# Attention and a mixture of experts on one core: another order of output, choice and down products in the expert stage

### What is the reference?

```python
x = x + tanh(g_xattn) * attention(layernorm(x), ctx, ctx)      # 16 heads, alibi bias
xf = layernorm(x)
p = softmax(xf @ gate_w.T)
# choice on p + gate_b: the two best of 4 groups of experts, then the two best experts in them
combine = (one_hot(idx, E) * weights[..., None]).sum(1)         # [tokens, 16], two entries a row
h = silu(xf @ We1 + be1) * (xf @ We3 + be3)                     # for each expert, 64 columns
y = einsum('te,ted->td', combine, h @ We2 + be2)
z = (silu(xf @ ws1 + bs1) * (xf @ ws3 + bs3)) @ ws2 + bs2       # shared expert, 128 columns
x = x + tanh(g_ffn) * (y + z)
```

### Which lines change?

SyncE sends the first output before group 2's weights. The pieces 4 to 6 of the second choice run one a chunk, piece 7 together with piece 6 at t = 20, one chunk later than before. The transposes of the weights of groups 2 and 3 stand at t = 21 and 22, not at 20 and 21. The down products of groups 0 and 1 keep their places; from group 2 on they run two chunks later (none at t = 23 and 24), and the third output goes from t = 32 to t = 34.

```diff
-LAG = 5
+LAG = 7
 DRAIN = 4
-WEIGHTS_AT = (5, 6, 20, 21)
-OUT_AT = (15, 23, 32)
-DOWNS = (0,) * 4 + (1,) * 6 + (2, 4, 6, 8)
+WEIGHTS_AT = (5, 6, 21, 22)
+OUT_AT = (15, 23, 34)
+DOWNS = (0,) * 4 + (1,) * 6 + (2, 4, 6, 8) + tuple(range(10, 19)) + (18,)
@@
             send_weights(0)
             send_weights(1)
+            send_out(0)
             send_weights(2)
-            send_out(0)
             send_weights(3)
@@
-                if 14 <= t < 18:
+                if 14 <= t < 21:
                     choose(1, t - 14)
-                if t in (18, 19):
-                    choose(1, 2 * t - 32)
-                    choose(1, 2 * t - 31)
+                if t == 20:
+                    choose(1, 7)
                 if t - 1 in OUT_AT:
                     finish(OUT_AT.index(t - 1))
```

### What does the profiler show before the change?

One profiled execution on the slowest core, in us unless ns is written; L12 is line 12 of the kernel. 1 busy time (PEld: TensorE's weight loads), 2 busy tenths in 40 slices (PEclk: granted clock), 3 DMA queues, 4 the chain that ended last, 5 costly groups with the idle time before them and its releaser, 6 DMA issues.

```text
span 235.9 us, 6341 instructions
## 1 busy us (share of the span) xinstructions
PE 212.9 (90%) x2411; PEld 141.3 (60%) x2413; DVE 170.9 (72%) x416; ACT 141.5 (60%) x224; POOL 115.4 (49%) x185
## 2 busy tenths in 40 slices
PE   8668799999999999998988999999999698899992
PEld 2235566666676666666665667776666365566651
DVE  6997799999999899998899597633699822333421
ACT  3225799889878798788697683842732262234211
POOL 1674356577766576755212200178745005855540
PEclk9999999999999999999999999999999999999998
DMA  6990000000000000000000000395910049596001
GB/s 193 268 264 12 4 0 7 6 3 3 4 0 3 3 3 4 0 4 4 3 3 0 3 3 0 89 232 139 232 35 0 0 97 224 133 227 134 19 26 44
DMA packets 17097, 14.30 MB, mean 61 GB/s; under 512 B 5018, under 2 KB 12781, under 8 KB 17069
## 3 DMA queue, kind: packets, MB, share of 16 engines
q1 hardware_dynamic: 16774, 13.48, 24.3%
q10 hardware_dynamic: 294, 0.44, 0.5%
HBM read 12.73 MB, written 1.18 MB: 59 GB/s over the span
## 4 chain that ended last, share of the span: by engine, by line
PE 48%; DVE 31%; issue 7%; DMA 5%; ACT 4%; SPq 1%; POOL 1%; DVEq 0%; ACTq 0%; POOLq 0%
DVE negmax L631 14%; PE bank_av L1408 5%; PE bank_st L1408 4%; PE bank_av L1235 4%; DMA cb<-combine_scratch 3%; PE bank_s L1167 3%; PE bank_t L1385 3%; PE bank_t L1180 3%; PE bank_t L1387 2%; PE bank_t L1386 2%; PE bank_t L1208 2%; PE bank_s L1385 2%; PE bank_s L1387 2%; PE bank_s L1386 2%; DVE q2T L624 2%
## 5 line engine op out<-in xcount | busy, mean ns | idle before, releaser
L631 DVE TENSOR_REDUCE negmax<-bank_s 128x6 f32<-128x768 f32 x64 | 60.8, 950 | 5.9 <-PE bank_s L1196 5.1
L1026 ACT ACTIVATE prob<-bank_st 128x768 f32<-128x768 f32 x64 | 52.1, 814 | 11.5 <-PE bank_st L1224 10.1
L557 POOL TENSOR_TENSOR hid<-u,cb 128x512 f32<-128x512 f32 x32 | 40.6, 1282 | 37.4 <-DMA cb<-combine_scratch 19.8
L1020 ACT COPY qkT<-bank_t 128x1024 bf16<-128x1024 bf16 x32 | 32.3, 1008 | 7.1 <-PE bank_t L1180 7.1
L1167 PE MATMUL bank_s<-maskb 64*128 64x128 bf16 x256 | 18.4, 219 | 11.2 <-DVE negmax L631 9.5
L951 DVE SCALAR_TENSOR_TENSOR u<-bank_t,bcol,s 128x512 f32<-128x512 f32 x18 | 13.5, 749 | 20.6 <-ACT s L1110 17.6
L1110 ACT ACTIVATE s<-bank_t,bcol 128x512 f32<-128x512 f32 x18 | 12.4, 687 | 24.7 <-PE bank_t L1387 24.7
L476 POOL TENSOR_SCALAR qcat<-negmax 128x8 bf16<-128x8 f32 x28 | 6.5, 234 | 35.8 <-DVE negmax L638 35.8
L1167 PEld LDWEIGHTS bank_s<-maskb 64*128 64x128 bf16 x256 | 8.3, 94 | 25.4 <-issue 23.0
L1110 ACT ACTIVATE s<-bank_s,bcol 128x512 f32<-128x512 f32 x17 | 11.7, 687 | 18.9 <-PE bank_s L1387 18.8
L951 DVE SCALAR_TENSOR_TENSOR u<-bank_s,bcol,s 128x512 f32<-128x512 f32 x17 | 12.7, 748 | 13.1 <-ACT s L1110 7.5
(11 more groups left out here) (184 smaller groups left out, 528.1 us busy)
## 6 DMA issues: line engine op xcount, KB each, us to landing
cb<-combine_scratch SPq DMA_DIRECT2D x32, 256.0 KB, 5.8
w<-We_in SPq DMA_DIRECT2D x3, 512.0 KB, 3.9
y_out<-w SPq DMA_DIRECT2D x4, 256.0 KB, 4.6
xs<-x_in SPq DMA_DIRECT2D x1, 896.0 KB, 7.0
cs<-ctx_in SPq DMA_DIRECT2D x1, 896.0 KB, 9.7
maskf<-masks_in ACTq DMA_DIRECT2D x1, 320.0 KB, 4.0
w<-ws_in SPq DMA_DIRECT2D x3, 64.0 KB, 3.7
xs<-x_in SPq DMA_DIRECT2D x1, 128.0 KB, 3.0
```

The source lines that it names most:

```text
L557: g.tensor_tensor(hid[:, r % H_BUFS, :], u[:, c % U_BUFS, :], cb[:, part % CB_BUFS, r % CB_STEP, :], ALU.mult).then_inc(hid_done, 1)
L631: v.tensor_reduce(negmax[:, j % 2, 2 * a:2 * a + 2, :], bank_s[:, :, 0:3 * P].rearrange("p h (n s) -> p h n s", s=P), AX_X, ALU.max, negat ...
L1020: s.copy(qkT[:, j, :, :], ps_t).then_inc(qk_ready, 1)
L1026: s.activation(prob[:, j % 2, 2 * a:2 * a + 2, :], bank_st[:, :, 0:3 * P], ACT.Exp).then_inc(exp_done, 1)
```

### How long did it take before?

| what | value |
| --- | --- |
| time, median of 3 (lowest to highest) | 237.38 us (236.98 to 238.61) |
| the profiled execution: time, span | 237.65 us, 235.9 us |
| TensorE matmul busy | 212.9 us (90%) |
| VectorE busy | 170.9 us (72%) |
| ScalarE busy | 141.5 us (60%) |
| GpSimd busy | 115.4 us (49%) |
| TensorE matmul busy from 180 to 190 us | 8.01 us |
| from 190 to 200 us | 9.35 us |
| from 200 to 210 us | 8.96 us |
| from 210 to 220 us | 10.00 us |

### What was predicted before the run?

TensorE was taken to bound the last 60 us except at three waits. Gains of 1.2 + 1.3 + 0.3 = 2.8 us gave 234.6 us, range 233.6 to 236.0 us.

### Did it help?

Faster: a run takes 1.3% less time than it did.

The changed kernel takes 234.31 us (median of four executions, 234.07 to 235.11) against 237.22 us before (236.98 to 238.61): a ratio of 0.9871, 95% interval 0.9836 to 0.9906. In a second comparison it took 233.65 us against 237.12 us (ratio 0.9844, 0.9804 to 0.9885). All ratios leave out two slow executions, one of 239.5 us of the kernel with the choice as before and one of 689.74 us of the kernel with the down products as before.

A forecast was written before the change was run, and what follows sets the result against it.

The forecast's parts named there:

- the three waits: In the last 60 us, the only places where TensorE can win time: 1.2, 1.3 and 0.3 us, 2.8 us together.
- The store: Second term: first output's store no longer behind group 2's broadcasts; VectorE loses its 5.19 us wait, TensorE wins 1.3 us.
- The choice: First term: wait of group 2's weight transposes for the second choice falls from 2.00 to about 0.7 us; 1.2 us won.
- The down products: Third term: wait at group 2's first routed product falls from 0.65 us to 0.3 us; won, 0.3 us.
- the first two gains: 1.2 us at group 2's weight transposes and 1.3 us from the store, said to put TensorE ahead at the third wait.
- The tail: After the last hidden products: eight down products at GpSimd's 1.28 us, not 0.86 us, would cost 3.4 us, giving 238.0 us.

### Why the prediction came true, and where it missed

The main cause: TensorE bounds the expert stage, and the change takes away most of what it lost there to waiting. By the medians it took 237.22 us before and 234.31 us after, 2.9 us less; sending the first output's store ahead of the broadcasts of group 2's weights gives 1.1 us of that alone, and the choice's new order with the later down products gives the other 1.8 us, but only together. In the one pair of traces the loss went from 4.44 us to 0.74 us: 1.45 us ahead of the transposes of group 2's weights, 0.94 us at group 2's first routed down product, and 1.31 us at chunk 27 of the 36, whose hidden products waited through VectorE for that store. TensorE's work is the same, and it runs to the end of the chain, so what it doesn't wait comes off the time. The prediction said 234.6 us, faster by 2.8 us. It had the three waits and their causes right. Its terms were less good than its total, and that the total came within 0.3 us is in part luck: the three terms were not independent, and the third is one for which the traces and the times do not agree.

- *The store.* The prediction had 1.3 us for taking the first output's store out from behind the eight broadcasts of group 2's weights, 1.04 us of idle time and an estimate for refilling the pipeline. The traces show 1.31 us, and with this edit alone the kernel took 236.12 us against 237.21 us, 1.1 us less. The store takes 7.3 us from issue to landing behind the broadcasts and 2.2 us ahead of them; the second output is built in the same buffer and cannot be written before the store has landed.
- *The choice.* The prediction had 1.2 us, with a wait of about 0.7 us left of 2.00 us. Its own figures (TensorE 2.3 us later, the choice 0.9 us later) leave 0.6 us and give 1.4 us, so the term is a slip in the sum and not in the mechanism: 1.45 us were won and 0.54 us of wait are left. With the choice and the transposes put back to their old places the kernel took 235.65 us, 2.0 us above the changed one of the same runs.
- *The down products.* Against the traces this is the term that was mis-sized: 0.3 us predicted, 0.94 us measured. The prediction took the loss before from the idle row, 0.65 us, where progress shows 0.94 us. It then left a wait of 0.3 us, without a sum for it. With broadcasts as long as in the trace before, 6.54 us from the first issue to the first use, the wait would have been about 0.2 us; they took 4.92 us, and TensorE came 1.4 us after its operand was ready. The broadcasts took that short a time in all four profiles with the choice's new order, and longer in all four with the old one, which the prediction did not have. In the times the term cannot be found alone: with the store early and the down products late, but the choice in its old order, the kernel took 236.32 us and 235.65 us in two runs, against 236.12 us with the store early alone.
- *A wrong reason in the same step.* The prediction had TensorE ahead there by the first two gains. The store's gain comes at chunk 27, behind the first routed down product, which stands between chunks 26 and 27; it cannot count there.
- *What the prediction treated as a sum is none.* It added three gains as if each stood by itself. With the store put back behind the weights, and all else changed, the kernel took 242.38 us, 5 us slower than before: the store lands at about 204 us whatever TensorE has won, and chunk 27 can't start before; two down products are then still to be done that the kernel before had behind it, and in the 5 us of idling the granted clock fell to 0.50, which cost about 1.9 us by an estimate from its trace. With the down products put back it took 235.45 us: the choice's 1.46 us were lost again as 1.59 us of waiting for the broadcast weights. The sum was right only because all three parts were there.
- *The tail.* The way to a slower kernel that the prediction named, eight down products at GpSimd's 1.28 us, did not come: seven routed ones, fourteen passes, took 6.17 us, 0.44 us each. GpSimd had four products ready and made three more while TensorE used them up.

### What carries over to other kernels?

Where one engine bounds a stage, list the places where it waits and ask of each wait what lands at a fixed time whatever is won before it; such a gate has to go first, or the other gains turn into a longer wait at it. A store that frees a buffer doesn't belong in the queue behind a row of transfers as large that are needed later (7.3 us to landing here, against 2.2 us). Try two changes that lean on each other together as well as alone: here each of two won nothing that could be told apart, and both 1.8 us. And read a stall from the engine's progress, start to start of the same instruction in successive chunks, as the idle column shows less than was lost (0.65 us for 0.94 us, 1.04 us for 1.31 us).

### What did the runs show of the hardware?

**The store behind the broadcasts.** The same store, 256 KB, in the changed kernel (issued at 179.7 us, with nothing else in flight) and then in the kernel with the store late (issued at 198.2 us, behind eight broadcasts of 256 KB):

```profile
L396 SPq DMA_DIRECT2D y_out<-w x1: 407/407/407, 179.7 to 179.7; - x1
...
DMA to landing us min/median/max: 2.2/2.2/2.2
```

```profile
L396 SPq DMA_DIRECT2D y_out<-w x1: 595/595/595, 198.2 to 198.2; - x1
...
DMA to landing us min/median/max: 7.1/7.1/7.1
```

It took 7.1 us instead of 2.2 us. The Trainium skill ("DMA: Bandwidth & Descriptors", section "Issuing engines are not separate DMA queues") says that transfers run on the same 16 DMA engines and interleave, whichever engine issued them; by that, issuing the store from another engine would not have given it DMA engines of its own. No run here tried that.

**The time of the broadcasts.** From the first issue to GpSimd's first product they took 6.54 us before and 4.92 us after. With the choice in its old order the other profiles show 5.01, 5.78 and 6.32 us, with the new order 4.85, 4.92 and 4.96 us, so the order of the choice parts them. The transfers are the same, but one transfer of another queue, marked "instruction" (0.02 MB), falls differently. In the kernel before (between 193.50 and 193.75 us, then the eight issues of the broadcasts):

```profile
q8 instruction: 1, 0.02, 31.7%
...
L408 SPq DMA_DIRECT2D cb<-combine_scratch x8: 573/607/1337, 190.8 to 196.0; - x8
...
DMA to landing us min/median/max: 4.0/6.7/7.8
```

and in the changed kernel (between 191.25 and 191.50 us):

```profile
q8 instruction: 1, 0.02, 21.9%
...
L408 SPq DMA_DIRECT2D cb<-combine_scratch x8: 585/606/608, 191.7 to 196.2; - x8
...
DMA to landing us min/median/max: 3.7/5.4/7.0
```

With the new order it starts 0.1 to 0.4 us ahead of the first broadcast's issue in all four profiles. With the old order it starts among the broadcasts: 2.9 us behind the first issue at 6.54 us and at 6.32 us, 2.2 us behind it at 5.78 us, and 4.5 us behind it at 5.01 us. One of the eight issues then also takes 1.1 to 1.4 us, for 0.6 us of the others. That this transfer is the cause fits all eight profiles but is not shown, as no run moved it alone. The difference between 6.54 and 5.78 us is the reason why the loss at the first routed down product was 0.94 us in one trace and 0.19 us in another that was the same up to there but for the store.

**TensorE's clock.** After an idle stretch of 4.97 us it stood at 0.50, its lower level of 1.2 GHz, and came back to 1.00 at about 211 us. After a wait of 2.00 us it fell to 0.50 in one profiled execution, for about 3 us, and did not in three others with the same wait. Chunk 20 to 21 took 6.13 us there (186.77 to 192.90) and the next one 3.07 us, against 4.88 and 2.69 us, so 1.6 us went with the clock. The Trainium skill ("TensorE: Matmul & The Clock Gate", section "HAM oscillation — how this bites in real kernels") says that a wait for data can throttle the array again, so that the next work starts slow; the row of 4.97 us agrees; those of 2.00 us show that a shorter wait can be enough, or not. In the two profiles of the changed kernel, whose longest wait there is 0.54 us, the clock stayed at 1.00 from 180 to 220 us.
